# Gated attention and a top-2 expert layer: conversions of weights and tokens dealt anew among three engines

**Profiler page.** The page is one execution under the profiler, slowest core; times in us unless marked ns, Lnnn a source line. Parts: engine busy times, 40 slices in busy tenths (PEclk is TensorE's granted clock), DMA queues, the critical chain, the costliest instruction groups (busy, mean ns, idle before and its releaser), DMA issues.

```text
span 175.0 us, 5178 instructions
## 1 busy us (share of the span) xinstructions
PE 156.1 (89%) x1729; PEld 132.7 (76%) x1730; DVE 120.6 (69%) x303; ACT 119.6 (68%) x283; POOL 107.9 (62%) x158
## 2 busy tenths in 40 slices
PE   6889999988579999799988999999999999989940
PEld 2348976933269989698977798999999998978830
DVE  2488699888768868999997345465558657433594
ACT  3495866897558999999994377475665756458700
POOL 0089973599749989298996426644477486320830
PEclk9999999999978999999999999999999999999997
DMA  5999952198799849785907844676548754606706
GB/s 169 405 353 372 372 165 101 17 350 283 243 297 337 308 132 367 250 242 158 331 4 275 309 188 170 262 294 239 186 190 313 273 225 166 242 3 221 264 4 240
DMA packets 20501, 40.80 MB, mean 233 GB/s; under 512 B 2581, under 2 KB 11263, under 8 KB 20482
## 3 DMA queue, kind: packets, MB, share of 16 engines
q1 hardware_dynamic: 17664, 34.24, 55.7%
q0 software_dynamic: 1936, 4.73, 8.1%
q10 hardware_dynamic: 882, 1.58, 2.4%
HBM read 24.79 MB, written 4.60 MB: 168 GB/s over the span
## 4 chain that ended last, share of the span: by engine, by line
PE 45%; POOL 23%; issue 13%; DMA 7%; DVE 6%; SPq 1%; ACT 1%; DVEq 1%; POOLq 1%
POOL w_lo L446 13%; PE bank L1406 5%; PE bank L1419 5%; PE bank L1415 5%; PE bank L1416 5%; PE bank L1407 5%; PE bank L1408 5%; DMA w_hi<-y_table 3%; PE bank L1282 3%; POOL probT L474 3%; PE bank L1249 3%; DMA probT<-x_table,gidx 3%; POOL y_table L493 2%; POOL probT L459 2%; PE bank L1265 2%
## 5 line engine op out<-in xcount | busy, mean ns | idle before, releaser
L687 ACT ACTIVATE bank<-bank,b1T 128x128 f32<-128x128 f32 x152 | 42.2, 342 | 26.5 <-PE bank L1408 23.3
L1419 PE MATMUL bank<-w_hi,lnT 128*128 (+1 forms) x152 | 41.4, 273 | 0.0
L1415 PE MATMUL bank<-w_hi,cf 128*128 (+1 forms) x152 | 41.4, 273 | 0.0
L1416 PE MATMUL bank<-w_lo,cf 128*128 (+1 forms) x152 | 41.4, 273 | 0.0
L446 POOL TENSOR_TENSOR w_lo<-stage,w_hi 128x256 bf16<-128x256 f32 x48 | 38.7, 838 | 0.4
L1038 DVE TENSOR_TENSOR lnT<-bank,cf 128x512 bf16<-128x512 f32 x38 | 26.1, 686 | 16.3 <-ACT cf L694 15.1
L574 ACT ACTIVATE w_hi<-stage 128x1024 f16<-128x1024 f32 x28 | 28.8, 1049 | 5.6 <-DMA stage<-in_w 5.6
L1406 PE MATMUL bank<-cfT,stage 128*128 128x128 f16 x176 | 30.7, 219 | 1.1 <-issue 0.8
L1408 PE MATMUL bank<-cfT,stage 128*128 128x128 f16 x176 | 30.7, 219 | 0.0
L1407 PE MATMUL bank<-cfT,stage 128*128 128x128 bf16 x176 | 30.7, 219 | 0.0
L1406 PE MATMUL bank<-cfT,w_hi 128*128 128x128 f16 x128 | 23.7, 226 | 3.6 <-DVE lnT L1038 1.8
(11 more groups left out here) (220 smaller groups left out, 328.7 us busy)
## 6 DMA issues: line engine op xcount, KB each, us to landing
stage<-in_w SPq DMA_DIRECT2D x32, 512.0 KB, 5.3
stage<-w_hi SPq DMA_DIRECT2D x11, 512.0 KB
stage<-w_lo SPq DMA_DIRECT2D x11, 512.0 KB
xs<-in_x SPq DMA_DIRECT2D x2, 512.0 KB, 5.5
stage<-y_table SPq DMA_DIRECT2D x4, 256.0 KB, 3.4
w_hi<-y_table SPq DMA_DIRECT2D x4, 256.0 KB, 5.5
out<-stage SPq DMA_DIRECT2D x4, 256.0 KB, 2.1
cfT<-in_ctx_turned ACTq DMA_DIRECT2D x2, 256.0 KB, 4.1
```

The costliest lines, as they stand in the source:

```text
L687: last = nc.scalar.activation(h, h, ACT.Gelu, bias=bias)
L1415: mm(o, h_hi[:, u, c, :], w2_hi[:, ex, 1, c, :], start=(c == 0), stop=False)
L1416: mm(o, h_hi[:, u, c, :], w2_lo[:, ex, 1, c, :], start=False, stop=False)
L1419: last = mm(o, h_lo[:, u, c, :], w2_hi[:, ex, 1, c, :], start=False, stop=(c == HC - 1))
```

**Timings so far.**

| | before |
|---|---|
| median of 3 runs | 177.39 us (176.47 to 177.64) |
| the profiled execution: its own time, its span | 176.89 us, 175.0 us |
| PE (TensorE matmul) busy | 156.1 us (89%) |
| DVE (VectorE) busy | 120.6 us (69%) |
| ACT (ScalarE) busy | 119.6 us (68%) |
| POOL (GpSimd) busy | 107.9 us (62%) |
| mean granted TensorE clock | 0.985 |

**Reference program.**

```python
def reference(x, ctx, g_xattn, g_ffn, Wq, bq, Wk, bk, rw1, rw2, w1, b1, w2, b2):
    # x (4, 256, 256), ctx (4, 256, 128), w1 (8, 256, 1024), w2 (8, 1024, 256), all float32
    q, k = ctx @ Wq.T + bq, ctx @ Wk.T + bk
    attention = softmax(q @ k.transpose(0, 2, 1), axis=-1)
    mixed = einsum('bln,bmn->blm', layernorm(x), attention)
    x = x + tanh(g_xattn[0]) * mixed
    y = layernorm(x)
    probs = softmax(gelu(y @ rw1) @ rw2, axis=-1)
    wgt, idx = top_k(probs, 2)
    out = zeros_like(y)
    for e in range(8):
        Ye = gelu(y @ w1[e] + b1[e]) @ w2[e] + b2[e]
        Ce = gelu(b1[e]) @ w2[e] + b2[e]
        for k in range(2):
            mask = idx[..., k] == e
            active = any(mask)
            out = out + active * wgt[..., k:k + 1] * where(mask[..., None], Ye, Ce)
    return x + tanh(g_ffn[0]) * out
```

**Change tried.** The low parts of quarters 4, 5 and 9 move from VectorE to GpSimd, and the low parts of token batches 2 and 3 from GpSimd to VectorE. GpSimd makes both parts of quarter 23, whose high part ScalarE made. ScalarE casts quarter 6 earlier, sends all four token batches before quarter 7, and runs up to one half block ahead with the later casts. GpSimd starts the first gather after three of the four pieces of quarter 9. VectorE's four groups of side work, and the small matmuls between them, stand one block sooner, with two bank regions swapped for it. Low parts on VectorE are placed anew among the blocks. 20 filler matmuls instead of 14 stand between the codes and the first transposes of gathered tokens. TensorE reads the loop's scalars half a block sooner.

```diff
--- before.py
+++ after.py
@@ -244,7 +244,7 @@
         tr_p, probT_ready = sem("tr_p"), sem("probT_ready")
         mixed, x2_ready, xn_ready = sem("mixed"), sem("x2_ready"), sem("xn_ready")
         tr_xn, xnT_ready, xnT_v, rh_done, rh_ready, logits = sem("tr_xn"), sem("xnT_ready"), sem("xnT_v"), sem("rh_done"), sem("rh_ready"), sem("logits")
-        high_ready, split_ready = sem("high_ready"), sem("split_ready")
+        high_ready, split_ready, split_ready_v = [sem(n) for n in ("high_ready", "split_ready", "split_ready_v")]
         table_sent = [sem("table_sent0"), sem("table_sent1")]
         choice_ready, counted, onehot_ready, rest_ready, codes_done, index_ready, eb_ready = [
             sem(n) for n in ("choice_ready", "counted", "onehot_ready", "rest_ready", "codes_done", "index_ready",
@@ -269,8 +269,8 @@
             sem(n) for n in ("first_scaled", "first_added", "both_added", "all_added")]
         in_y = [[sem(f"in_y{k}_{q}") for q in range(T // 2)] for k in range(TOPK)]
 
-        DVE_QUARTERS = (4, 5, 9, 10, 11, 12, 13, 15, 17, 18, 19, 21, 22, 24, 25, 26, 28, 29, 30, 31)
-        POOL_HIGHS = (0, 1, 2, 3)
+        DVE_QUARTERS = (10, 11, 12, 13, 15, 17, 18, 19, 21, 22, 24, 25, 26, 28, 29, 30, 31)
+        POOL_HIGHS = (0, 1, 2, 3, 23)
 
         def high_done(q):
             mine = [k for k in range(q + 1) if (k in POOL_HIGHS) == (q in POOL_HIGHS)]
@@ -341,6 +341,9 @@
             if static(i):
                 return gathered[i % 4], 16 * (i // 4 + 1)
             return gathered[u], 8 * (i - u) - 16
+
+        def token_parts(b):
+            return split[b][:, :, 0:D], split[b][:, :, D:2 * D].bitcast(BF16)
 
         block = ctx.enter_context(nc.Block())
 
@@ -437,15 +440,19 @@
         def _(pool):
             wait = pool.wait_ge
 
+            def pieces(q, a, b):
+                for n in range(a, b, PIECE):
+                    last = nc.gpsimd.tensor_tensor(out=w_lo[:, q, n:n + PIECE], in0=stage[:, q % RING, n:n + PIECE],
+                                                   in1=w_hi[:, q, n:n + PIECE], op=ALU.subtract)
+                if b == QW:
+                    last.then_inc(lo_pool, 1)
+
             def lows(a, b):
                 for q in range(a, b):
                     if by_dve(q):
                         continue
                     wait(*high_done(q))
-                    for n in range(0, QW, PIECE):
-                        last = nc.gpsimd.tensor_tensor(out=w_lo[:, q, n:n + PIECE], in0=stage[:, q % RING, n:n + PIECE],
-                                                       in1=w_hi[:, q, n:n + PIECE], op=ALU.subtract)
-                    last.then_inc(lo_pool, 1)
+                    pieces(q, 0, QW)
 
             def own(a, b):
                 for q in range(a, b):
@@ -455,7 +462,7 @@
 
             def token_low(b):
                 wait(high_ready, b + 1)
-                hi_p, lo_p = split[b][:, :, 0:D], split[b][:, :, D:2 * D].bitcast(BF16)
+                hi_p, lo_p = token_parts(b)
                 nc.gpsimd.tensor_tensor(out=lo_p, in0=lnx[:, 2 * b:2 * b + 2, :], in1=hi_p,
                                         op=ALU.subtract).then_inc(split_ready, 1)
 
@@ -496,14 +503,19 @@
                     oob_is_err=False).then_inc(scattered[y_slot(i, u)], 16)
 
             own(0, 4)
-            for b in range(4):
-                token_low(b)
-            lows(6, 9)
+            token_low(0)
+            lows(4, 5)
+            token_low(1)
+            lows(5, 9)
+            wait(*high_done(9))
+            pieces(9, 0, QW - PIECE)
             wait(index_ready, 1)
             wait(zero_sent, 32)
             for u in range(2):
                 wait(table_sent[u], 32)
-            for i in range(4):
+            gather(0, 0)
+            pieces(9, QW - PIECE, QW)
+            for i in range(1, 4):
                 gather(i, i % 2)
             refill(4, 0, 0, 16)
             refill(5, 1, 1, 16)
@@ -515,8 +527,8 @@
             refill(7, 1, 3, 16)
             lows(20, 21)
             put(1, 1)
+            own(23, 24)
             put(2, 0)
-            lows(23, 24)
             put(3, 1)
             wait(index_ready, 2)
             refill(NS, 0, 4, 32)
@@ -570,6 +582,8 @@
 
             def high(a, b):
                 for q in range(a, b):
+                    if q in POOL_HIGHS:
+                        continue
                     act.wait_ge(in_w[q % RING], 16 * (q // RING + 1))
                     nc.scalar.activation(w_hi[:, q, :], stage[:, q % RING, :], ACT.Copy).then_inc(hi_ready, 1)
 
@@ -622,7 +636,10 @@
                 nc.scalar.activation(split[b][:, :, 0:D], lnx[:, 2 * b:2 * b + 2, :], ACT.Copy).then_inc(high_ready, 1)
 
             def send(b):
-                act.wait_ge(split_ready, b + 1)
+                if b < 2:
+                    act.wait_ge(split_ready, b + 1)
+                else:
+                    act.wait_ge(split_ready_v, b - 1)
                 act.dma_start(x_table[1 + L * b:1 + L * b + L, :].rearrange("(p j) n -> p j n", p=P),
                               split[b][:, :, :]).then_inc(table_sent[b % 2], 16)
 
@@ -654,6 +671,7 @@
             high(5, 6)
             xnT_copy(0)
             token_high(0)
+            high(6, 7)
             xnT_copy(1)
             second_deviation(2)
             token_high(1)
@@ -665,18 +683,13 @@
             router_gelu(2)
             token_high(3)
             router_gelu(3)
-            high(6, 9)
-            send(0)
-            high(9, 10)
-            send(1)
-            high(10, 11)
-            send(2)
-            send(3)
-            high(11, 12)
+            for b in range(B):
+                send(b)
+            high(7, 13)
             act.wait_ge(choice_ready, 1)
             nc.scalar.activation(elg[:, :, :], dlg, ACT.Exp).then_inc(elg_ready, 1)
             nc.scalar.activation(warm[:, 2:3], tg[:, 0:1], ACT.Gelu)
-            high(12, 16)
+            high(13, 16)
 
             def gelu_half(i, u, e, half):
                 act.wait_ge(h_done, 2 * i + half + 1)
@@ -695,7 +708,7 @@
                                      bank[(0 if u == 0 else 6) + half][:, :].rearrange("p (c n) -> p c n", n=P),
                                      ACT.Copy).then_inc(hh_ready, 1)
 
-            at_half = (16, 17, 18, 20, 21, 22, 23, 24, 25, 27, 28, 29, 30, 31, 32, 32, 32)
+            at_half = (16, 17, 18, 20, 21, 22, 24, 25, 26, 28, 29, 30, 31, 32, 32, 32, 32)
             act.wait_ge(in_bias, 16)
             for i in range(NS):
                 for half in range(2):
@@ -874,9 +887,11 @@
             nc.vector.tensor_copy(dumb[:, :], dcode)
             nc.vector.tensor_scalar(col0[:, :], cst[:, C_IOTA:C_IOTA + P], 0.0, None,
                                     ALU.is_equal).then_inc(small_ready, 1)
-            low(4)
-            low(5)
-
+            for b in (2, 3):
+                dve.wait_ge(high_ready, b + 1)
+                hi_p, lo_p = token_parts(b)
+                nc.vector.tensor_tensor(out=lo_p, in0=lnx[:, 2 * b:2 * b + 2, :], in1=hi_p,
+                                        op=ALU.subtract).then_inc(split_ready_v, 1)
 
             def e_bc(ap):
                 return ap.unsqueeze(1).broadcast_to(te)
@@ -967,7 +982,7 @@
                 rslot, blk_i = [spare[:, TOPK * T * n:TOPK * T * (n + 1)].bitcast(I32) for n in (1, 2)]
                 slotb = spare[:, TE:2 * TE].rearrange("p (t e) -> p t e", t=T)
                 rprod = spare[:, 2 * TE:4 * TE].rearrange("p (k t e) -> p k t e", k=TOPK, t=T)
-                same = bank[5][:, D:D + TOPK * T * REST].rearrange("p (k n) -> p k n", n=REST)
+                same = bank[4][:, D:D + TOPK * T * REST].rearrange("p (k n) -> p k n", n=REST)
                 rank_te = rank_s[:, :].rearrange("p (t e) -> p t e", t=T)
                 step(nc.vector.tensor_copy(starts, st_[:, :]))
                 step(nc.vector.tensor_tensor(out=slotb, in0=rank_te, in1=e_bc(starts), op=ALU.add))
@@ -1015,7 +1030,7 @@
 
             def rest_of_indices(spare):
                 dve.wait_ge(codes_done, 2)
-                c = bank[4][:, D:D + REST]
+                c = bank[5][:, D:D + REST]
                 step(nc.vector.tensor_copy(code[:, N_EXP:BLOCKS], c))
                 step(nc.vector.scalar_tensor_tensor(out=gidx[:, N_EXP:BLOCKS], in0=code[:, N_EXP:BLOCKS], scalar=-1.0,
                                                     in1=c, op0=ALU.mult, op1=ALU.max))
@@ -1123,35 +1138,35 @@
 
             scatter_rows(0, N_EXP, first, scratch[:, 0:N_EXP])
             counts_of_choices()
-            low(9)
             low(10)
+            low(11)
             xT_copy(0, 0)
-            low(11)
             low(12)
+            low(13)
             xT_copy(1, 1)
-            low(13)
             hidden_low(0, 0, 0)
-            ahead = {0: (15,), 1: (18,), 2: (19,), 3: (22,), 4: (25,), 5: (26,), 6: (30,)}
-            behind = {0: (17,), 2: (21,), 3: (24,), 5: (28, 29), 6: (31,)}
```

(23 more changed lines are left out.)

**Effect.** Run time went up by 4.5%.

The change makes the kernel slower: 185.8 us (median of 10 runs, 184.3 to 190.0) against 177.4 us, a ratio of 1.045 (95% interval 1.041 to 1.050). The profiled execution took 186.77 us, with a span of 184.9 us, 9.9 us longer than before. Two of the experiments' profiled executions, those with the gathers moved and with the casts of quarters 7 and 8 moved, fell in slower executions, with a front some 3 us longer than in the others; only durations and orders inside them are used.

The account below looks back on a forecast made before the run. TensorE, nearly always busy from the first block at 49 us, was taken as the bound; hand-over 2.4 us plus blocks 1.1 us gave 3.5 us, from 177.4 to 173.9 us, 8 times in 10 between 172.4 and 176.0 us.

Parts of the forecast that it names:

- The hand-over gains 2.4 us: From front to blocks: 1.7 us from a clock that stays full plus 0.7 us from a sooner first gather.
- the way that was named for "slower": Front: eleven GpSimd pieces at 0.84 us, gather near 45.5 us, slow clock, about 178.6 us; slower by over 1%: 0.05.
- The indices come when they did: End of the front: first gather expected just after the indices, near 43.6 us, 0.7 us sooner than before.
- The blocks gain about 1.1 us: Inside blocks: net gain from removing TensorE's 0.51 us wait and perhaps half of its 1.28 us wait, less a new wait.
- The new wait that the step allowed for: In two blocks: two low parts beside side work make TensorE wait, already counted in the net 1.1 us; no own size.

**Why the prediction was wrong.**

The forecast was 173.9 us, faster by 3.5 us; measured were 185.8 us, slower by 8.4 us. The main cause is that work on which later work waits was put later in the engines' program order. In the front this was the low part of weight quarter 9 on GpSimd, held up by ScalarE's cast of quarter 7; in the blocks, VectorE's low parts, 31 above all. With only the front part of the change the kernel took 180.8 us against 177.8 us before; with only the block part 182.2 us.

- **"The hand-over gains 2.4 us" failed.** The step counted 1.7 us for a clock that stays full after the end of the front and 0.7 us for a first gather that starts sooner, and looked at the first gather alone. TensorE's idle 2.67 us ahead of block 0 did go, but that won no time: block 0 began at 48.71 us, and at 48.78 us before. Six more fillers took 1.3 us of the idle time, and the rest went because the fillers began 1.5 us later. The clock stayed full there, as forecast (1.00 from 46 to 54 us, where it had been 0.57 from 50 to 54 us). But block 1's tokens came later: TensorE waited 4.72 us for them, and the clock then fell to 0.72 and 0.86 in two windows of 4 us, which loses 1.7 us, as much as before. The second gather was issued at 48.06 us and not 45.71 us, behind the last piece of quarter 9. It also was longer under way, 7.7 us from issue to landing in place of 4.6 us, while five weight loads were issued between 47.97 and 51.90 us (two before). In the two kernels told of next, whose next load was issued 2.1 and 5.8 us after the second gather, that gather took 3.3 and 3.5 us. So the loads are the likely reason for the longer way; no run changed them alone.
- **The chain behind it.** VectorE took over two token batches; ScalarE's sends of those stood ahead of its cast of quarter 7; GpSimd was idle 2.09 us for that cast and ended quarter 9 at 47.9 us, while the indices were ready at 44.9 us. Before, VectorE made that low part, and the load that needs its buffer was issued at 45.95 us, not 47.97 us. With quarters 7 and 8 cast ahead of those sends and quarter 9 ended ahead of the first gather, the front part took 176.5 us in place of 180.8 us, 1% faster than before. That shows the chain as a whole; both edits were made in one run, and their shares were not taken apart. Moving alone the last piece of quarter 9 behind the first four gathers took away the wait for block 1's tokens, which shows that this wait hangs on the piece's place and on the loads that follow it, but the kernel took 187.0 us: the load of quarter 15 waits for that piece, and its cast stands ahead of block 0's gelu, so that TensorE waited 5.73 us there.
- **The first gather was late, but not by the way that was named for "slower".** That way was: eleven pieces of 0.84 us each, a first gather near 45.5 us, a slow clock in block 0 and 178.6 us. The pieces took 6.96 us, 0.63 us each, as in the forecast itself. The first gather did start at 45.27 us and not at the forecast 43.6 us, but because quarter 7's cast ran from 37.0 to 38.1 us (assumed near 36.3 us) and the indices were 1.5 us late; that the time came near 45.5 us was chance. It cost nothing at block 0, which began as before with a full clock: this gather landed 3.4 us after its issue, and 4.5 us before the change.
- **"The indices come when they did" was assumed and failed.** VectorE's small casts, 0.22 us each before, took 0.70 us beside GpSimd's low parts, so the choice of experts began 1.5 us later, and the indices were ready at 44.9 us, not 43.5 us. The Trainium skill, page "SBUF — State Buffer", section "Who interferes with whom", says that a VectorE cast in a mode with two ports and a GpSimd operation lock each other out of a shared pair of ports for a whole instruction. The trace agrees: the casts run at the pace of GpSimd's 0.63 us pieces; in which mode they ran no row shows. By the kernel at 176.5 us, which has the same slow casts, this is not the cause of the loss.
- **"The blocks gain about 1.1 us" failed.** The step took side work one block sooner to remove part of TensorE's waits of 1.28 and 0.51 us. Both waits did go, and blocks 3 to 5 ran 1.7 us faster; but with only the front part of the change they ran 1.2 us faster too, so that gain can't be put down to the side work. The new wait that the step allowed for, at two low parts beside side work, did not come in those blocks. What failed is that the step counted VectorE's work per block and not when each low part is due. Low part 18 went from block 1 to block 2, behind the side work of block 1; quarter 24 can only be loaded after it. With only the block part of the change its load was issued at 69.5 us in place of 64.3 us, and the last load at 85.2 us in place of 81.6 us. In the changed kernel ScalarE waited 2.28 us, until 86.9 us, for the load of quarter 28, which went out at 79.7 us, behind low part 22 (75.2 us before); TensorE then waited 1.68 us. Neither part of the change shows that wait alone, so it is a cost of both together. Low part 29 moved from behind block 5 to block 6, and TensorE waited 1.78 us for it. The first fetch of weights for the loop can't start ahead of it either; that fetch went from 92.1 us to 98.6 us. With all low parts put back and the rest of the block part kept, the kernel took 177.0 us, equal to before, in place of 182.2 us.
- **Low part 31 alone cost 3.0 to 3.6 us.** It stood behind the copy of block 6's result, which can't start until TensorE has finished that block's second product; TensorE then waits for copy and low part, 2.23 us, and the clock falls to 0.62 in a window of 4 us. With this one instruction back ahead of the copy the changed kernel took 182.2 us, 3.6 us less between the medians and 3.0 us less by the ratios to the kernel before.

**What to carry to other kernels.**

For each piece of work that is dealt to another engine or moved, list who waits for it next (the next load into its buffer, a send, the next gather, the wait for the last weight) and check the due time of each, not the busy time that an engine gains. These engines ran their instructions in program order here, so look at what now stands ahead of it: an instruction behind a copy that waits for the consumer can't hide behind that consumer. A wait taken away at one hand-over must be followed to the next one; here the second gather, and not the first, set the time.

**What the runs showed of the hardware that was not expected.**

- A 128x128 cast on VectorE from float32 to a 16-bit type took 0.22 us in the kernel before and 0.70 us beside GpSimd's subtractions, over three times as long. A row of before, then of the front part with quarters 7 and 8 cast sooner (176.5 us):

```profile
31.48 0.22 DVE L871 CAST identb<-cst 128x128 bf16<-128x128 f32 x1
```

```profile
34.80 0.71 DVE L883 CAST identb<-cst 128x128 bf16<-128x128 f32 x1
```

- The issue of a gather on GpSimd took 0.94 to 1.14 us in most cases, but 1.77 and 1.38 us for the second and third of the changed kernel, and a piece that takes 0.63 us elsewhere took 1.46 us just ahead of them, while VectorE made low parts. In the kernel before, gathers issued beside VectorE's low parts took 0.95 to 1.13 us. No run took that apart.
- The gather that landed 4.6 us after its issue in the kernel before took 7.7 us with five 512 KB weight loads issued between 0.1 us before and 3.8 us after it, and 3.3 and 3.5 us in the two kernels that issued none in the first 2 us after it. No run changed the loads alone.
